# First layer of a graph network: node-type features as a 3-row product table and a one-hot matmul, x fetched first in two halves

## What was changed

The first layer's weights are now read as six chunks of 128 rows (768), not seven. The last 128 rows of each weight, the ones for the type features, are multiplied on TensorE in float32 with the transposed type embedding: `emb_t` holds the three embeddings in columns 0 to 2 and again in 32 to 34, so one product gives a 35-row table; ScalarE writes it as float16 and VectorE overwrites rows 32 to 34 with the low parts. A one-hot matrix of the node types with the same 35 rows picks the row of each node, in one matmul at the end of each early product. Two tables (root) are made before the transposes, six (relations) between the node tiles of the second root half. VectorE no longer builds type features in `acc`. x is loaded in two halves by the queue of SyncE, behind the edges and ahead of the weights, and statistics wait for each half by itself; the bias is loaded at the start; GpSimd takes the reciprocal root of the variance before it splits the first weight.

```diff
 QC = 2 * TP
-LAYERS = ((7, 896, "1"), (7, 768, "2"), (6, 768, "3"))
-WMAX = 7 * 448
+LAYERS = ((6, 896, "1"), (7, 768, "2"), (6, 768, "3"))
+WMAX = 7 * 384
+TYPE_ROWS = 35
 NODE_COLS = ((0, 418), (418, 416), (834, 416))
...
         eye8 = sb("eye8", [128, EXPERTS])
-        node_type = sb("node_type", [128, NT], I32)
-        type_f = sb("type_f", [128, NT])
+        emb_t = sb("emb_t", [128, TYPE_ROWS])
         top_val = sb("top_val", [128, NT, 8])
...
         zeros = sb("zeros", [128, 512], F16, onehot)
+        type_rel = sb("type_rel", [64, 2 * NREL, 448], F16, onehot)
         onehot.close()
...
         early = ExitStack()
-        early_rows = [[sb(f"early_{q}{r}", [128, NT, 448], F16, early) for q in ("hi", "lo")] for r in range(NREL)]
+        early_rows = [[sb(f"early_{q}{r}", [128, NT, 448], F16, early) for q in ("hi", "lo")] for r in range(NREL - 1)]
+        raw = ExitStack()
+        type_raw = sb("type_raw", [128, NREL, 896], F32, raw)
+        raw.close()
+        early_rows.append([sb(f"early_{q}2", [128, NT, 448], F16, early) for q in ("hi", "lo")])
         early_hi, early_lo = ([e[q] for e in early_rows] for q in range(2))
...
         tile_i = sb("tile_i", [128, EJ], I32, edge)
+        root_raw = sb("root_raw", [128, 896], F32, edge)
         edge.close()
...
                 w = a[f"root{nm}"] if r is None else a[f"rel{nm}"][r]
-                v = w.rearrange("(k p) n -> p k n", p=128)[:, :, c * Oc:(c + 1) * Oc]
+                v = w[0:128 * K, :].rearrange("(k p) n -> p k n", p=128)[:, :, c * Oc:(c + 1) * Oc]
                 steps.append((L, c, r, piece(v, K, Oc, "y_full", NT * (8 * L + n + 1))))
...
         p32_flat = p32[:, :, :].rearrange("p a b -> p (a b)")
+        type_rows = hT_lo[0:TYPE_ROWS, 3:5, :].rearrange("p a n -> p (a n)").bitcast(I32)
+        type_onehot = hT_hi[0:TYPE_ROWS, 6, :]
         block = ctx.enter_context(nc.Block())
...
+        def type_part(n):
+
+            if n < 2:
+                return hT_lo[0:TYPE_ROWS, 6, 448 * n:448 * (n + 1)]
+            return type_rel[0:TYPE_ROWS, n - 2, :]
+
+        def type_bank(n):
+
+            return n if n < 2 else 4 + (n - 2) % 4
+
         def early_back_rows(z):
...
                        "edges_in")
+            for h in range(2):
+                spread(sp, lambda lo, hi: acc[lo:hi, 5 * h:5 * h + 5, 0:D], node_view(a["x"][5 * h * TP:(5 * h + 5) * TP, :]),
+                       f"x_in{h}")
...
                           channel_multiplier=cols_, allow_small_or_imprecise_dtypes=True).then_inc(sem("pad_ready"), 1)
+            pool.memset(emb_t[:, :], 0.0).then_inc(sem("pad_ready"), 1)
             pool.memset(minus_half[:, :], -0.5).then_inc(sem("half_ready"), 1)
...
-            split_to(0)
             power("n0", rstd)
...
             act.dma_start(b1_cols[:, :], a["b1x"]).then_inc(sem("consts_in"), 16)
-            act.dma_start(node_type[:TP, :], a["node_type"]).then_inc(sem("consts_in"), 16)
             act.dma_start(router32[:, :, :], a["router"].rearrange("(k p) n -> p k n", p=128)).then_inc(sem("consts_in"), 16)
-            spread(act, lambda lo, hi: acc[lo:hi, :, 0:D], node_view(a["x"]), "x_in")
-            for t in range(3):
-                spread(act, lambda lo, hi: bias_b[lo:hi, 128 * t:128 * (t + 1)],
-                       lambda lo, hi: a["emb"][t:t + 1, :].broadcast_to([hi - lo, 128]), "emb_in")
-            act.wait_ge(sem("pad_ready"), 2)
+            act.dma_start(root_raw[:, :], a["root1"][D:896, :]).then_inc(sem("types_in"), 16)
+            act.dma_start(type_rows, a["node_type"].rearrange("p m -> (p m)").rearrange("(o n) -> o n", o=1
+                          ).broadcast_to([TYPE_ROWS, N])).then_inc(sem("types_in"), 16)
+            spread(act, lambda lo, hi: bias_b[lo:hi, 0:896], all_rows(a["b1"]), "bias_in")
+            act.wait_ge(sem("pad_ready"), 3)
+            for c in (0, 32):
+                act.dma_start(emb_t[:, c:c + 3], a["emb"].rearrange("t d -> d t"), allow_slow_non_contiguous=True).then_inc(sem("types_in"), 16)
             for t, d in zip(pad_records, table_dram.values()):
...
-            act.wait_ge(sem("h0_ready"), 1)
-            spread(act, lambda lo, hi: bias_b[lo:hi, 0:896], all_rows(a["b1"]), "bias_in")
-            transposed("t0", 7, ACT.Copy)
+            def types_high(n):
+                act.wait_ge(sem("type_full"), n + 1)
+                act.activation(type_part(n), ps[0:TYPE_ROWS, type_bank(n), 0:448], ACT.Copy).then_inc(sem("type_high"), 1)
+
+            for n in range(2):
+                types_high(n)
+            transposed("t0", KD, ACT.Copy)
+            act.wait_ge(sem("slots_ready"), 1)
+            act.dma_start(type_raw[:, :, :], a["rel1"].rearrange("r k n -> k r n")[D:896, :, :]).then_inc(sem("type_raw_in"), 16)
+            for n in range(2, 2 + 2 * NREL):
+                types_high(n)
             relational(0, "early")
...
                 for m in range(NT):
+                    if tag == "n0" and m % 5 == 0:
+                        dve.wait_ge(sem(f"x_in{m // 5}"), PARTS)
                     for h in range(2):
...
-            dve.wait_ge(sem("consts_in"), 64)
-            then(dve.tensor_copy(type_f[:TP, :], node_type[:TP, :]))
-            for t in range(3):
-                ins = dve.tensor_scalar(share[:TP, t, :], type_f[:TP, :], float(t), None, ALU.is_equal)
-            then(ins)
-            dve.wait_ge(sem("x_in"), PARTS)
-            dve.wait_ge(sem("emb_in"), 3 * PARTS)
-
-            def embed():
-
-                for t in range(3):
-                    for m in range(NT):
-                        e, row_, one = acc[:TP, m, D:896], bias_b[:TP, 128 * t:128 * (t + 1)], share[:TP, t, m:m + 1]
-                        if t == 0:
-                            ins = dve.tensor_scalar(e, row_, one, None, ALU.mult)
-                        else:
-                            ins = dve.scalar_tensor_tensor(e, row_, one, e, ALU.mult, ALU.add)
-                    then(ins)
-
-            normalize_stats("n0", embed)
+            dve.wait_ge(sem("types_in"), 64)
+            onehot_rows = type_onehot.rearrange("p (m n) -> p n m", n=TP)
+            type_of = type_rows.rearrange("p (n m) -> p n m", m=NT)
+            dve.tensor_scalar(pidx[32:TYPE_ROWS, 1:2], pidx[32:TYPE_ROWS, 0:1], -32.0, None, ALU.add)
+            then(dve.tensor_scalar(onehot_rows, type_of, pidx[0:TYPE_ROWS, 0:1], None, ALU.is_equal))
+            dve.tensor_scalar(onehot_rows[32:TYPE_ROWS], type_of[32:TYPE_ROWS], pidx[32:TYPE_ROWS, 1:2], None,
+                              ALU.is_equal).then_inc(sem("types_ready"), 1)
+
+            def types_low(n):
+
+                dve.wait_ge(sem("type_high"), n + 1)
+                low = type_part(n)[32:TYPE_ROWS]
+                dve.tensor_tensor(low, ps[32:TYPE_ROWS, type_bank(n), 0:448], low, ALU.subtract
+                                  ).then_inc(sem("types_ready"), 1)
+
+            normalize_stats("n0", lambda: [types_low(n) for n in range(2)])
             for m in range(NT + 2):
...
                 if m >= 2:
-                    low_parts("t0", m - 2, 7, False)
+                    low_parts("t0", m - 2, KD, False)
...
                             left(m)
+                            if n == 1 and m >= 4:
+                                types_low(m - 2)
                             if n == 0:
...
             dve.wait_ge(sem("adj_first"), PACKED_OVER)
-            router_parts("m0", "consts_in", 64)
+            router_parts("m0", "consts_in", 48)
             normalized_transposed("n1", pack="m0")
...
-            def node_rows(K, m, w, p, c0=0, c1=None):
+            def node_rows(K, m, w, p, of_type=None):
...
                     ins = three(p, (cols(hT_hi[:, k, :], m * TP, TP), cols(hT_lo[:, k, :], m * TP, TP)),
-                                (wh[:, k, :], wl[:, k, :]), k == 0, k == K - 1)
+                                (wh[:, k, :], wl[:, k, :]), k == 0, of_type is None and k == K - 1)
+                if of_type is not None:
+                    pe.wait_ge(sem("types_ready"), of_type + 2)
+                    ins = pe.matmul(p, type_onehot[:, m * TP:(m + 1) * TP], type_part(of_type), start=False, stop=True)
                 return ins
+
+            def types(n):
+
+                if n < 2:
+                    pe.wait_ge(sem("types_in"), 64)
+                    raw = root_raw[:, 448 * n:448 * (n + 1)]
+                else:
+                    pe.wait_ge(sem("type_raw_in"), 16)
+                    pe.wait_ge(sem("rank_used"), HALVES)
+                    if n >= 6:
+                        pe.wait_ge(sem("types_ready"), n - 2)
+                    c, r = divmod(n - 2, NREL)
+                    raw = type_raw[:, r, 448 * c:448 * (c + 1)]
+                pe.matmul(ps[0:TYPE_ROWS, type_bank(n), 0:448], emb_t[:, :], raw, start=True, stop=True
+                          ).then_inc(sem("type_full"), 1)
...
                             pe.wait_ge(sem("y_free"), NT * n + m + 1)
```

(10 more changed lines are left out.)

## The computation

```python
def rgcn_conv(h, src, dst, edge_type, w_rel, w_root, bias):
    xw = jnp.einsum('nd,rde->rne', h, w_rel)
    msg = xw[edge_type, src]
    ...
    msg = msg * inv[dst, edge_type][:, None]
    agg = jax.ops.segment_sum(msg, dst, num_segments=num_nodes)
    return agg + h @ w_root + bias
...
h = jnp.concatenate([x, node_emb[node_type]], axis=-1)      # 768 + 128 = 896
h = jax.nn.relu(rgcn_conv(h, src, dst, edge_type, w_rel1, w_root1, b1))
...
x = x + _L0_gnn_ref(_layernorm(x, axis=-1), node_type_3, ...)
```

## Baseline

| | before |
|---|---|
| median of three runs | 3762.2 us |
| profiled execution, its own time | 3766.08 us |
| its span | 3764.3 us |
| TensorE busy | 3074.1 us (82%) |
| VectorE busy | 1880.9 us (50%) |
| ScalarE busy | 817.4 us (22%) |
| GpSimd busy | 487.2 us (13%) |
| mean granted TensorE clock | 0.891 |

### One profiled run, no edit

How to read it: one execution, slowest core, us unless ns; L and a number is a source line. 1 busy time by engine, 2 the same in 40 slices (tenths; PEclk the granted TensorE clock), 3 DMA queues, 4 the chain that set the end, 5 groups by cost and what they waited for, 6 DMA issues and landing times. The chain is left out here.

```text
span 3764.3 us, 65598 instructions
## 1 busy us (share of the span) xinstructions
PE 3074.1 (82%) x22308; PEld 2314.6 (61%) x22309; DVE 1880.9 (50%) x4289; ACT 817.4 (22%) x1614; POOL 487.2 (13%) x252
## 2 busy tenths in 40 slices
PE   4999998789999999999995583957788878765786
PEld 3655654447778888788884462746556665554565
DVE  7677766751121111211116554255777787777342
ACT  1000001110010000110011241001545654452353
POOL 2010110000001010011104422010000000002222
PEclk7999999999999999999996695978889888885798
DMA  4011122001100000000002364010000000003665
GB/s 106 18 59 42 53 66 63 1 25 48 48 19 20 24 28 13 17 25 25 25 1 57 118 208 119 13 62 9 13 13 13 1 13 13 13 9 96 180 185 125
DMA packets 78471, 186.61 MB, mean 50 GB/s; under 512 B 8400, under 2 KB 49598, under 8 KB 75256
## 3 DMA queue, kind: packets, MB, share of 16 engines
q1 hardware_dynamic: 54902, 98.69, 8.3%
q10 hardware_dynamic: 13530, 50.47, 4.9%
q0 software_dynamic: 9888, 35.49, 4.0%
HBM read 138.33 MB, written 50.10 MB: 50 GB/s over the span
## 5 line engine op out<-in xcount | busy, mean ns | idle before, releaser
L1457 PE MATMUL ps<-whi,hT_hi 128*125 128x384 f16 (+1 forms) x1840 | 619.8, 337 | 25.8 <-DVEq L1243 13.1
L1458 PE MATMUL ps<-wlo,hT_hi 128*125 128x384 f16 (+1 forms) x1840 | 618.9, 336 | 0.0
L1459 PE MATMUL ps<-whi,hT_lo 128*125 128x384 f16 (+1 forms) x1840 | 618.5, 336 | 0.0
L1532 PE MATMUL ps<-y_hi,adj 125*125 125x384 f16 (+1 forms) x1500 | 496.3, 332 | 20.5 <-DVE y_lo L1022 20.5
L1533 PE MATMUL ps<-y_lo,adj 125*125 125x384 f16 (+1 forms) x1500 | 495.7, 331 | 0.0
L1033 DVE SCALAR_TENSOR_TENSOR acc<-ps,inv_cnt,acc 125x384 f32 (+1 forms) x180 | 115.2, 640 | 521.2 <-PE ps L1533 521.2
L438 POOL CAST whi<-wraw 128x2304 f16<-128x2304 f32 (+4 forms) x40 | 84.2, 2105 | 2239.8 <-PE ps L1459 2144.7
L1457 PEld LDWEIGHTS ps<-whi,hT_hi 128*125 (+1 forms) x1840 | 253.2, 138 | 95.8 <-issue 26.4
L1458 PEld LDWEIGHTS ps<-wlo,hT_hi 128*125 (+1 forms) x1840 | 253.3, 138 | 65.3 <-issue 0.6
L1459 PEld LDWEIGHTS ps<-whi,hT_lo 128*125 (+1 forms) x1840 | 252.9, 137 | 64.8
L774 ACT ACTIVATE p_hi<-ps 125x500 f16<-125x500 f32 x300 | 268.6, 1057 | 7.1 <-PE ps L1759 7.1
(11 more groups left out here) (279 smaller groups left out, 6382.8 us busy)
## 6 DMA issues: line engine op xcount, KB each, us to landing
wraw<-in_rel SPq DMA_DIRECT2D x6, 1568.0 KB, 6.9
wraw<-in_wi SPq DMA_DIRECT2D x8, 1152.0 KB, 5.7
w_raw<-in_wo SPq DMA_DIRECT2D x8, 1152.0 KB, 8.2
wraw<-in_w SPq DMA_DIRECT2D x8, 1152.0 KB, 6.0
w_raw<-in_w SPq DMA_DIRECT2D x8, 1152.0 KB, 8.4
wraw<-in_rel SPq DMA_DIRECT2D x6, 1344.0 KB, 6.2
wraw<-in_rel SPq DMA_DIRECT2D x6, 1152.0 KB, 5.6
token_rows<-packed_rows SPq DMA_DIRECT2D x20, 336.0 KB
```

The source lines that it names most:

```text
L1457: pe.matmul(p, xh, wh, start=first, stop=False)
L1458: pe.matmul(p, xh, wl, start=False, stop=False)
L1459: return pe.matmul(p, xl, wh, start=False, stop=last)
L1532: pe.matmul(ps[:TP, 2 + u, 0:Oc], x, ys_hi[:TP, s, 0:Oc], start=(s == 0), stop=False)
```

## Measured

About level: a run takes 0.24% less time than it did.

The changed kernel takes 3751.93 us (median of 11 runs, 3749.72 to 3757.32) against 3762.2 us (11 runs, 3756.97 to 3764.93): a ratio of 0.9976, 95% interval 0.9967 to 0.9984. It is faster by 0.24%, 10 us where 42 were forecast. The profiled execution took 3756.2 us, 4 us above that median.

The account below looks back on a forecast made before the run. The prediction took TensorE as the bound once products run and VectorE before them. Its terms, 31 (fewer matmuls) - 3 (table products) + 1 (shorter splits) + 13 (start) = 42 us, gave 3720 us, range 3704 to 3737.

Parts of the forecast that it names:

- That TensorE bounds the early products: Once products run, TensorE was taken as the bound: busy in all 50 us from 150 to 200 us, VectorE in 34.
- The 31 us for 160 matmuls fewer: Early products: 80 each lose three of 21 matmuls and gain a one-hot one, saving 160 x 0.195 = 31 us.
- The 1 us for splits that are a seventh shorter: GpSimd's weight splits shrink by a seventh, with six chunks for seven; counted as 1 us gained.
- The 3 us for six float32 products that make the type tables: Six small float32 products among the second root's tiles add about 0.5 us each to TensorE's path, 3 us in all.
- The 13 us gained at the start: Before the products, where VectorE sets the pace, vanishing embedding sums and smaller changes were to gain 13 us.
- The comparisons were counted at 3 us: Two one-hot comparisons ahead of the statistics cost some 3 us; x arriving earlier by about as much or more offsets them.
- 13.7 us of work that vanishes: Embedding sums holding normalization from 44.40 us, when the reciprocal root is ready, until 58.07 us disappear: 13.7 us gained.
- a few us: The first split, now after the reciprocal root, stretches normalization a few us, against about 1.5 us from the missing seventh chunk.
- The fear of late embedding loads: Transposed embedding loads landing some 40 us late hold up VectorE; start loses about 30 us, time near 3772 us; slower: 0.03.

## Afterwards

### Why the prediction was wrong

The main cause: each new piece was priced by the nearest row of the old kernel, and the stops that GpSimd's splits give VectorE were counted at a few microseconds for one split. The change gained 10 us (3762.2 to 3751.93 us) and not 42 because three costs came with it. Each of the 80 early products (one tile of 125 nodes with one half of a weight) ends in a one-hot matmul over 35 rows that takes 0.24 us more than one over 128 rows. Two one-hot comparisons on VectorE take 5.5 us each. And two splits (GpSimd writing a weight as high and low float16 halves) stop VectorE during normalization. With all three undone and the rest of the change kept, the kernel took 3723.9 us, where 3720 had been forecast; its last early tile came 44.8 us sooner than before the change (586.64 - 541.84), and its first tile 15.1 us sooner (80.56 - 65.42).

- **That TensorE bounds the early products held.** From 150 to 200 us it is busy in all 50 us, as before, and the lead at the last early tile (586.64 - 576.22 = 10.42 us) is nearly the lead of the spans at the end (3764.3 - 3754.4 = 9.9 us).
- **The 31 us for 160 matmuls fewer, at 0.195 us each and all on TensorE's path, was the first step that failed.** The three removed matmuls of a tile came back as 0.57 us, but the one that replaced them cost 0.43 us, not 0.19: the step from tile to tile fell from 6.07 to 5.93 us only. With the one-hot matmul widened to 128 rows by zeros it fell to 5.69 us, and the kernel took 3741.54 us; with TensorE's wait in front of it taken once per ten tiles it stayed at 5.93 us, and the kernel took 3754.31 us. So it is the number of contracted rows. Also not every tile was on the path: where one product of ten tiles ends and the next begins, the split sets the pace.
- **The 1 us for splits that are a seventh shorter was mis-sized.** At a change of product VectorE stands still as long as GpSimd's subtraction runs (6.18 us beside 6.12 before, 5.34 beside 5.27 after), and TensorE waits for its permutation tiles. A split became 1.21 us shorter, and the steps across the seven changes gained 7.2 us. The first steps behind them gained another 5.7 us, where the granted clock was higher as well (1.00 for 0.66 from 340 to 350 us); how much of this the clock gave is not shown. With the 8.3 us of the other steps it is 21 us where 32 were counted.
- **The 3 us for six float32 products that make the type tables was mis-sized.** Each lengthens its tile from 5.93 to 6.81 us, 5.2 us in all.
- **The 13 us gained at the start was the second step that failed, and the largest: the first tile came 5.6 us later (86.16 for 80.56 us).** Four of its terms were wrong.
  - The comparisons were counted at 3 us, balanced by x coming sooner. They took 11.05 us, since they write elements 250 bytes apart; in node order they took 1.72 us and the kernel 3744.3 us. x was no bound: with the comparisons short, the statistics began at 28.56 us without a wait, 3.2 us sooner than before the change. The edges, though, came later: VectorE took up the last of them at 8.44 us instead of 5.78, for which no run gives the reason.
  - The embedding sums were counted as 13.7 us of work that vanishes. They did vanish, and normalization began at 50.09 us instead of 58.11. But some 8.5 us of the 13.7 were no work of theirs: two of the 20 sums lasted 2.88 and 6.27 us beside the cast (2.89 us) and the subtraction (6.11 us) of the second split, the others 0.35 us at most. The split stayed in the program, and its stop went over to normalization.
  - The first split beside normalization was to stretch it by "a few us". Two splits fell on it, and from normalization to the first product it took 29.05 us where it had been 18.15. With the first split back ahead of the reciprocal root and the second behind normalization it took 16.6 us, and the kernel 3742.98 us. Before the change the first split ran during the statistics, which it does not slow (9.29 us before, 9.30 after without it), and the second during the embedding sums; moving the reciprocal root ahead of the splits put both on the path.
  - The products were taken, without a word on it, to start at full clock, as before. In the profiled execution they started at half: from 70 to 80 us the granted clock was 0.50 where it had been 1.00, and the first tile took 7.0 us from first matmul to result instead of 4.3. What decides this is open. In a run that differs only in a wait behind this point the products began at full clock, and the first tile came at 82.73 us. With the comparisons short, the transposes ahead of the products paused for up to 4.1 us and the products began at full clock; with the splits out of the way they paused for 0.7 us at most, and the products began at half.
- **The fear of late embedding loads was not borne out**: the table product that needs them ran at 24.4 us.

One rule bears on the splits. The Trainium skill, "SBUF — State Buffer", section SBUF: two separate sides, states that GpSimd shares a port pair with a VectorE instruction that runs in a two-port mode, or that has two inputs in SBUF while GpSimd's instruction reads SBUF; whichever starts first holds the pair for its whole instruction, and the other blocks. The trace agrees with such a stop: 5.34 us for a 0.3 us instruction beside a subtraction of 5.27 us. In which mode VectorE's instruction ran, no row shows.

### What to carry to other kernels

Price a replacement instruction by its own shape, and read the distance from start to start on both sides of it: a matmul over 35 rows among full ones cost more (0.43 us) than a full one with zeros in the rows left over (0.19 us). Before you count a stretch of VectorE as work that will vanish, look at its single instructions: two of 20 held most of it, standing still beside GpSimd, and the stop moved on to whatever VectorE did next. For the same reason, when work is moved, look at what GpSimd runs at the new time; a reordering that looks free can put a block of 5 us on the only engine that matters. And write sequentially: a comparison of 1250 elements cost six times as much when its writes jumped from tile to tile.

### What the runs showed of the hardware that had not been expected

- A float16 matmul of 448 columns over 35 rows, between matmuls over 128 and 125 rows, occupies TensorE for 0.43 us; over 128 rows, 0.19 us.
- VectorE's comparison from int32 to float16 takes 0.86 us for 1250 elements written in order (0.7 ns each) and 5.53 us written 250 bytes apart (4.4 ns each). The Trainium skill, "SBUF — State Buffer", section Door 1: The DMA port swizzle, speaks of 16-byte lines, with a penalty for each access that goes to a new one; the two durations agree in direction, and no run separates this from other effects of the order.
- VectorE's statistics instruction is not stopped by a split (20 of them take 9.30 us with the split beside them and without), while an addition over ten elements is: it took 5.09 us beside GpSimd's subtraction of 5.26 us, and 0.17 us without one.
